# Pairing the query tiles of the first scores with the key tiles of the second scores in another order

## The chip, the cores and the metric

The kernel runs on one core of a Trainium2 chip. The metric is the device time of one execution in microseconds. Before the change the median of three runs is 2403.72 us (2395.87 to 2410.23).

## The reference

Two decoder layers on x of shape (4, 1024, 256), float32, each with self attention, cross attention and a feed-forward part, each followed by a layer norm of the residual sum. The change lies in the self attention of the first layer, which has 16 heads of width 16 and a causal mask:

```python
qkv = x @ w_in.T + b_in
q, k, v = (to_heads(t) for t in jnp.split(qkv, 3, axis=-1))      # (4, 16, 1024, 16)
scores = jnp.einsum('bhqd,bhkd->bhqk', q * scale, k) + causal_bias
attn = jax.nn.softmax(scores, axis=-1)
out = jnp.einsum('bhqk,bhkd->bhqd', attn, v)
x = _layernorm(x + (out.reshape(...) @ w_out.T + b_out))
```

## The kernel before, in words

The first stage of the kernel is this self attention, and all the rest (cross attention, feed-forward, second layer) follows behind it and is not touched. The stage is written out by hand for each engine as one loop over steps `k`; the engines meet only at semaphores.

The work comes in 16 groups: 4 batches times 4 groups of 4 heads. Each group has 8 query tiles and 8 key tiles of 128 rows. The scores are computed twice.

- The **first scores** (`first_scores`) have the queries on the partitions. They only serve to find the maximum of each row: VectorE (DVE) reduces them (line 717). Query tile j has (j+1)*128 columns for each head. Tiles 4 to 7 take one head at a time, 4 units; tiles 2 and 3 take two heads, 2 units; tiles 0 and 1 take all four heads in one unit.
- The **second scores** (`second_scores`) have the keys on the partitions and the maximum already taken off (three extra rows of the query operand hold it). ScalarE (ACT) turns them into exponentials (line 531). Key tile i has 1024 - 128*i columns for each head, in units of up to 512 columns: tiles 0 to 7 have 8, 8, 6, 5, 4, 4, 2 and 1 units.
- `values` multiplies the exponentials of a key tile with V, one call for each half of the queries (`c` is 1 or 0). Keys 4 to 7 have only the call for c = 1. It waits until ACT has made every exponential of its step.

Each step `k` of TensorE (PE) issues the first scores of one query tile of group k // 8, the second scores of one key tile of step s = k - 10, and the values of step s - 1. The key tiles go in the order `KEY_ORDER = (3, 2, 1, 0, 7, 6, 5, 4)`. The query tile of a step is given by `query_tile(k)`: 7 minus the key tile of the same step. So the pairs are, from k % 8 = 2 on, key 3 with query 4, key 2 with query 5, key 1 with query 6, key 0 with query 7, key 7 with query 0, key 6 with query 1, key 5 with query 2, key 4 with query 3. Query tiles of a group therefore go 2, 3, 4, 5, 6, 7, 0, 1.

Within a step the units are interleaved in `rounds`, as many as the longer of the two lists: each round issues one second unit and then its share of the first units. The values for c = 1 go into round 0 and those for c = 0 into round 1.

The first scores go through two slots of PSUM (`psA`): a unit waits until DVE has reduced the unit two before it. The second scores go through two slots of `psB`, freed by ACT. Every engine runs its list strictly in order, so a unit that waits for a slot holds up everything behind it on PE.

Some steps carry more: eight steps for each of batches 1 to 3 project queries and keys (`project_qk`, a psB slot, two ACT operations), eight project V (a psA slot, one DVE operation), eight project the output (a psA slot, five DVE operations). At k % 8 = 7 PE transposes the maxima of the finished group, DVE splits them in three parts (lines 647 to 651), and SyncE sends them through DRAM to the query operand; the second scores of that group begin three steps later. At k % 8 = 4 DVE takes, behind the first-score maxima of that step, the reciprocals of the softmax sums (line 683), which SyncE has sent through DRAM (lines 258 and 260).

In the text below a pair is named by its key tile and its query tile: key 0 / q7. A "clean" group is eight steps in a row without any projection.

Of the kernel before, what the change touches and what calls it, by code (L numbers as in the profile page):

```python
# [46 lines left out]
def decoder_kernel(nc, t, out):  # L47
    B, S, D = t["x"].shape
    K = t["ctxT"].shape[2]
    NT = S // P  # L50
# [119 lines left out]
    LEAD = 10  # L170
    UNITS = 8 * G * B
    KEY_ORDER = (3, 2, 1, 0, 7, 6, 5, 4)
    LAST = UNITS + LEAD

    def first_units(j):

        n = 1 if j >= 4 else 2 if j >= 2 else 4
        return [range(h, h + n) for h in range(0, 4, n)]

    def second_units(i):  # L180

        out = []
        for c in range(i // 4, NC):
            lo, hi = max(i * P, c * 512), (c + 1) * 512
            n = min(4, 512 // (hi - lo))
            out += [(range(h, h + n), lo, hi) for h in range(0, 4, n)]
        return out
# [4 lines left out]

    def query_tile(k):

        return NT - 1 - KEY_ORDER[(k - LEAD) % 8]

    def qk_unit(k):

        b, kk = k // 32 + 1, k % 32
        return (b, (kk - 2) // 2) if b < B and 2 <= kk <= 16 and kk % 2 == 0 else None  # L200
# [25 lines left out]
    with nc.Block() as block:  # L226
# [122 lines left out]
        def _(pe):  # L349
            na, nb = Tally(), Tally()  # L350

            def slot_a():
                if na.n >= 2:
                    pe.wait_ge(a_free, na.n - 1)
                return (na.up() - 1) % 2
# [31 lines left out]
            def first_scores(gg, heads, j):  # L387

                k = slot_a()
                w = (j + 1) * P  # L390
                for a, h in enumerate(heads):
                    at = a * (1024 // len(heads))
                    for lo in range(0, w, 512):
                        hi = min(w, lo + 512)
                        nc.tensor.matmul(psA[:, k, at + lo:at + hi], qst[0:QK_ROWS, gg % 3, h, j * P:(j + 1) * P],  # L395
                                         kst[0:QK_ROWS, gg % 3, h, lo:hi], start=True, stop=(hi != w))
                    last = nc.tensor.matmul(psA[:, k, at + w - P:at + w], identb[:, :], masku[:, :],  # L397
                                            start=False, stop=True)
                last.then_inc(a_full, 1)

            def second_scores(gg, heads, i, lo, hi):

                k = slot_b()
                for a, h in enumerate(heads):
                    at, diagonal = a * (hi - lo), lo == i * P
                    last = nc.tensor.matmul(psB[:, k, at:at + hi - lo], kst[0:MAX_ROWS, gg % 3, h, i * P:(i + 1) * P],  # L406
                                            qst[0:MAX_ROWS, gg % 3, h, lo:hi], start=True, stop=not diagonal)
                    if diagonal:
                        last = nc.tensor.matmul(psB[:, k, at:at + P], identb[:, :], maskl[:, :], start=False, stop=True)  # L409
                last.then_inc(b_full, 1)  # L410

            def values(gg, i, seen, c):

                lo, hi = max(i * P, c * 512), (c + 1) * 512
                if lo >= hi:
                    return
                pe.wait_ge(b_free, seen)
                if i == KEY_ORDER[0] and gg > 0:
                    pe.wait_ge(o_free, 2 * gg - 1 + c)
                b, g = gg // G, gg % G  # L420
                for h in range(4):
                    at = (4 * g + h) * (HD + 1)
                    last = nc.tensor.matmul(psO[32 * h:32 * h + 32, c, lo - c * 512:hi - c * 512],  # L423
                                            V[:, b % 2, i, at:at + 32],
                                            pbuf[:, i % 2, h, lo:hi], start=(i == KEY_ORDER[0]),
                                            stop=(i == (0, 4)[c]), tile_position=(0, 32 * h), skip_group_check=True)
                if c == 0 or i > 3:
                    last.then_inc(pv_done, 1)
# [9 lines left out]
            for k in range(LAST + 1):  # L438
                s = k - LEAD
                if k < UNITS and k % 8 == 0:  # L440
                    gg = k // 8
                    pe.wait_ge(stack_loaded[gg % 3], 192 * (gg // 3 + 1))
                if 0 <= s < UNITS and s % 8 == 0:
                    pe.wait_ge(maxrows_loaded, 16 * (s // 8 + 1))
                first = first_units(query_tile(k)) if k < UNITS else []
                second = second_units(KEY_ORDER[s % 8]) if 0 <= s < UNITS else []
                rounds = max(len(first), len(second))
                for u in range(rounds):
                    if u < len(second):
                        second_scores(s // 8, second[u][0], KEY_ORDER[s % 8], *second[u][1:])  # L450
                    for f in range(u * len(first) // rounds, (u + 1) * len(first) // rounds):
                        first_scores(k // 8, first[f], query_tile(k))
                    if u == 0 and s >= 1:
                        values((s - 1) // 8, KEY_ORDER[(s - 1) % 8], exps_at[s - 1], 1)
                    if u == 1 and s >= 1:
                        values((s - 1) // 8, KEY_ORDER[(s - 1) % 8], exps_at[s - 1], 0)
                exps_at[s] = nb.n
                if rounds == 0:
                    values((s - 1) // 8, KEY_ORDER[(s - 1) % 8], exps_at[s - 1], 1)
                if rounds < 2 and s >= 1:  # L460
                    values((s - 1) // 8, KEY_ORDER[(s - 1) % 8], exps_at[s - 1], 0)
                if qk_unit(k):
                    project_qk(*qk_unit(k))
                if k == LEAD - 1:
                    pe.wait_ge(consts_made, 3)
                if k == W_AT:
                    pe.wait_ge(summed, 2)
                    a = slot_a()
                    nc.tensor.matmul(psA[:, a, 0:2], ones[:, :], asum[:, :], start=True, stop=True).then_inc(a_full, 1)
                if k < UNITS and k % 8 == 7:  # L470
                    pe.wait_ge(a_free, na.n)
                    a = slot_a()
                    nc.tensor.transpose(psA[0:32, a, 0:P], negm[:, (k // 8) % 2, :, :].rearrange("p h j -> p (h j)"),
                                        ident[:, :]).then_inc(a_full, 1)
                if v_unit(k):
                    project_v(*v_unit(k))
                if out_unit(k):
                    project_out(*out_unit(k))
# [1136 lines left out]
    def finishing(s):  # L1615

        return s // 8 - 1 if 0 <= s // 8 - 1 < B else None
# [20 lines left out]
    for s in range(BEGIN, STEPS + 1):  # L1638
        e, f, m = finishing(s - 1), preparing(s), (s - 1) % 8
# [1403 lines left out]
```

## Time and profile before

| | |
|---|---|
| median of three runs | 2403.72 us |
| the profiled execution | 2410.23 us, span 2408.4 us |
| PE busy | 2086.6 us, 87% |
| DVE busy | 1446.7 us, 60% |
| ACT busy | 1214.8 us, 50% |
| granted TensorE clock, mean | 0.948 |
| exponentials, line 531, x608 | 330.1 us busy, 288.1 us idle ahead of them |
| maxima, line 717, x352 | 352.3 us busy, 187.9 us idle ahead of them |

The profiled execution is the longest of the three, 6.5 us above the median. The steps of the stage that the change touches run from 46 us to 788 us of the span. A busy time is the union of an engine's instructions. Matmuls overlap in the pipeline and their ends are modelled, so what a unit costs PE is read from the start of one matmul to the start of the next and not from its duration.

### The profile page before, as it was taken

Reading aid. Unit: us, or ns where it says so; the run is one execution under the profiler, and the core shown is the slowest. Engines: PE = TensorE matmul, PEld = TensorE weight load, DVE = VectorE, ACT = ScalarE, POOL = GpSimd, SP = SyncE. Lnnn points to the kernel's source line nnn. Section 1 sums busy time; section 2 is a strip of 40 time slices with the busy share of each in tenths; the row PEclk is TensorE's granted clock in tenths of the full one; section 3 lists DMA queues with packets and bytes.
Section 4 is the critical chain, followed back from the end, with each engine's and each line's share of the span. In section 5 each row is a group of like instructions: output and inputs, shape, how many; then the busy total and the mean of one; then the engine's idle time right before and its main releaser. Section 6 shows DMA issues by size and latency. Waiting matters only on the chain. (4 is left out here: it accounts for less than half of the span.)

```text
span 2408.4 us, 33268 instructions
## 1 busy us (share of the span) xinstructions
PE 2086.6 (87%) x11559; PEld 1184.7 (49%) x11586; DVE 1446.7 (60%) x2698; ACT 1214.8 (50%) x2773; POOL 767.5 (32%) x1082
## 2 busy tenths in 40 slices
PE   6888899889998689999999986989899967788887
PEld 3333344344343445565555554556566643445445
DVE  4665566466773265666887975565744345557645
ACT  2455445544646265566887860757532324354342
POOL 4251220220010200121543541574642322443333
PEclk8899899999999899999999998989999988899898
DMA  6445333433421200000110104100001166544320
GB/s 153 111 74 138 79 64 87 85 76 65 73 56 38 65 21 5 28 27 9 62 51 34 51 34 181 40 7 27 9 29 48 49 123 115 127 92 93 75 67 34
DMA packets 132520, 156.60 MB, mean 65 GB/s; under 512 B 36493, under 2 KB 102929, under 8 KB 132258
## 3 DMA queue, kind: packets, MB, share of 16 engines
q1 hardware_dynamic: 132354, 154.47, 26.8%
q8 instruction: 94, 1.54, 0.3%
q14 instruction: 72, 0.59, 0.1%
HBM read 107.55 MB, written 46.86 MB: 64 GB/s over the span
## 5 line engine op out<-in xcount | busy, mean ns | idle before, releaser
L531 ACT ACTIVATE pbuf_sb<-psB 128x512 f32<-128x512 f32 (+1 forms) x608 | 330.1, 573 | 288.1 <-PE psB L409 238.5
L717 DVE TENSOR_REDUCE negm_sb<-psA 128x1 f32<-128x640 f32 (+6 forms) x352 | 352.3, 1027 | 187.9 <-PE psA L397 180.7
L1258 ACT ACTIVATE pw_sb<-psA,nmx_sb 128x154 f32<-128x154 f32 x512 | 191.9, 389 | 133.6 <-DVE nmx_sb L1403 133.6
L406 PE MATMUL psB<-qst_sb,kst_sb 99*128 99x512 bf16 (+3 forms) x768 | 238.8, 341 | 16.8 <-issue 5.1
L395 PE MATMUL psA<-kst_sb,qst_sb 96*128 96x512 bf16 (+3 forms) x768 | 202.9, 341 | 23.8 <-DVE negm_sb L717 22.7
L1403 DVE TENSOR_REDUCE nmx_sb<-psA 128x4 f32<-128x616 f32 x128 | 101.9, 796 | 125.1 <-PE psA L1027 124.9
L423 PE MATMUL psO<-pbuf_sb,V_sb 128*32 128x512 f32 (+3 forms) x1536 | 166.8, 515 | 11.0 <-ACT OT_sb L517 8.9
L406 PEld LDWEIGHTS psB<-qst_sb,kst_sb 99*128 99x128 bf16 x768 | 76.3, 100 | 182.2 <-ACT pbuf_sb L531 129.1
L2919 DVE TENSOR_REDUCE negm_sb<-psA 128x2 f32<-128x320 f32 x256 | 116.1, 481 | 72.0 <-PE psA L2682 67.5
L2802 ACT ACTIVATE pb_sb<-psB 128x512 f32<-128x512 f32 x160 | 92.8, 601 | 131.8 <-PE psB L2692 128.6
L2449 DVE TENSOR_REDUCE nma_sb<-psA 128x1 f32<-128x1024 f32 x32 | 39.1, 1222 | 142.4 <-PE psA L2046 142.4
L980 PE MATMUL psO<-XT_sb,wq_x_sb 128*128 128x512 f32 x256 | 121.3, 597 | 0.0
L2682 PE MATMUL psA<-kst_sb,qst_sb 97*128 97x160 bf16 x512 | 82.7, 249 | 43.1 <-DVE negm_sb L2919 35.8
L2046 PE MATMUL psA<-qa_sb,ka_sb 128*128 128x512 f32 x256 | 118.2, 606 | 0.0
L980 PE MATMUL psO<-wo_x_sb,ox_sb 128*128 128x256 f32 x512 | 115.6, 379 | 1.7 <-DVE famw_sb L1489 0.9
L2046 PE MATMUL psO<-va_sb,pat_sb 128*128 128x256 f32 x512 | 115.9, 379 | 1.0 <-DVE pat_sb L2476 1.0
L568 POOL TENSOR_TENSOR OT_sb<-OT_sb,rden_sb 128x1024 f32<-128x1024 f32 x15 | 35.3, 2352 | 249.6 <-DMA rden_sb<-dens_dram 249.6
L395 PEld LDWEIGHTS psA<-kst_sb,qst_sb 96*128 96x128 bf16 x768 | 71.2, 102 | 78.7 <-DVE negm_sb L717 40.2
L554 POOL TENSOR_TENSOR q_sb<-q_sb,parts_sb 128x512 f32<-128x512 f32 x32 | 37.8, 1180 | 223.8 <-ACT parts_sb L511 223.6
L397 PE MATMUL psA<-masku_sb,identb_sb 128*128 128x128 bf16 x512 | 109.0, 227 | 0.0
L2046 PEld LDWEIGHTS psO<-va_sb,pat_sb 128*128 128x128 f32 x512 | 96.9, 190 | 22.6 <-issue 7.7
L1041 PE MATMUL psB<-ident_sb,pr_sb 128*128 128x128 f32 x512 | 83.6, 286 | 27.1 <-DVE pt_sb L1396 26.9
(308 smaller groups left out, 4568.9 us busy)
## 6 DMA issues: line engine op xcount, KB each, us to landing
qst_sb<-parts_dram SPq DMA_DIRECT2D x192, 128.0 KB, 4.6
rden_sb<-dens_dram SPq DMA_DIRECT2D x128, 128.0 KB, 2.6
parts_dram<-parts_sb SPq DMA_DIRECT2D x32, 384.0 KB, 2.9
kst_sb<-parts_dram SPq DMA_DIRECT2D x96, 128.0 KB, 7.5
x_dram<-X_sb SPq DMA_DIRECT2D x64, 128.0 KB, 1.7
y_dram<-yw_sb SPq DMA_DIRECT2D x16, 512.0 KB, 2.8
Y_sb<-y_dram SPq DMA_DIRECT2D x16, 512.0 KB, 9.1
parts_dram<-partsb_sb SPq DMA_DIRECT2D x16, 384.0 KB, 3.0
```

The costliest lines, as they stand in the source:

```text
L395: nc.tensor.matmul(psA[:, k, at + lo:at + hi], qst[0:QK_ROWS, gg % 3, h, j * P:(j + 1) * P], kst[0:QK_ROWS, gg % 3, h, lo:hi], start=True, ...
L397: last = nc.tensor.matmul(psA[:, k, at + w - P:at + w], identb[:, :], masku[:, :], start=False, stop=True)
L406: last = nc.tensor.matmul(psB[:, k, at:at + hi - lo], kst[0:MAX_ROWS, gg % 3, h, i * P:(i + 1) * P], qst[0:MAX_ROWS, gg % 3, h, lo:hi], st ...
L423: last = nc.tensor.matmul(psO[32 * h:32 * h + 32, c, lo - c * 512:hi - c * 512], V[:, b % 2, i, at:at + 32], pbuf[:, i % 2, h, lo:hi], sta ...
L531: nc.scalar.activation(pbuf[:, key % 2, heads[0]:heads[-1] + 1, lo:hi], psB[:, (nb.n - 1) % 2, 0:len(heads) * (hi - lo)] .rearrange("p (h ...
L717: nc.vector.tensor_reduce(out=negm[:, gg % 2, heads[0]:heads[-1] + 1, j], in_=psA[:, (na.n - 1) % 2, :].rearrange("p (h n) -> p h n", h=le ...
L980: last = nc.tensor.matmul(dst, lhsT(i), rhs(i), start=(i == 0), stop=(i == n - 1))
L1258: last = nc.scalar.activation(pw[:, m % 2, h, :], psA[:, m % 2, at:at + K], ACT.Exp, bias=nmx[:, m % 2, h:h + 1], accum_out=psx[:, m % 3, ...
L1403: nc.vector.tensor_reduce(out=nmx[:, m % 2, :].rearrange("p (b a) -> p a b", a=2), in_=psA[:, m % 2, :].rearrange("p (a n) -> p a n", a=2) ...
L2046: last = nc.tensor.matmul(dst, lhsT(i), rhs(i), start=(i == 0), stop=(i == n - 1))
L2802: nc.scalar.activation(pb1[:, v % 2, h, :], psB[:, (nb.n - 1) % 2, :], ACT.Exp).then_inc(b_free, 1)
L2919: nc.vector.tensor_reduce(out=negm1[:, gg % 2, 2 * half:2 * half + 2, j], in_=psA[:, 0, half * 512:half * 512 + 2 * KP].rearrange("p (a n) ...
```

## The change

`query_tile` gives the key tile itself and no longer 7 minus it. The pairs become key 3 / q3, key 2 / q2, key 1 / q1, key 0 / q0, key 7 / q7, key 6 / q6, key 5 / q5, key 4 / q4, and the query tiles of a group go 5, 4, 3, 2, 1, 0, 7, 6. Within a step, round u now issues first unit u and then second unit u, until each list is used up, and the first units are not spread any more. No instruction is added or removed. The semaphore counts that depend on the pairs (`a_slots`) follow by themselves.

```diff
     def query_tile(k):
 
-        return NT - 1 - KEY_ORDER[(k - LEAD) % 8]
+        return KEY_ORDER[(k - LEAD) % 8]
...
-                rounds = max(len(first), len(second))
-                for u in range(rounds):
+                for u in range(max(len(first), len(second))):
+                    if u < len(first):
+                        first_scores(k // 8, first[u], query_tile(k))
                     if u < len(second):
                         second_scores(s // 8, second[u][0], KEY_ORDER[s % 8], *second[u][1:])
-                    for f in range(u * len(first) // rounds, (u + 1) * len(first) // rounds):
-                        first_scores(k // 8, first[f], query_tile(k))
                     if u == 0 and s >= 1:
                         values((s - 1) // 8, KEY_ORDER[(s - 1) % 8], exps_at[s - 1], 1)
                     if u == 1 and s >= 1:
                         values((s - 1) // 8, KEY_ORDER[(s - 1) % 8], exps_at[s - 1], 0)
```

The order of PE in a clean group, at the end of the step of key 0 and the begin of that of key 7. Line 406 is a second unit, line 395 with 397 a first unit (409 and 397 add the mask), line 423 the values; in the changed file lines behind 460 have a number one lower. Before:

```order
L406 MATMUL psB<-qst_sb,kst_sb 128x512 [waits f_b_free] x2
L395 MATMUL psA<-kst_sb,qst_sb 128x512 [waits f_a_free]
L395 MATMUL psA<-kst_sb,qst_sb 128x512
L397 MATMUL psA<-masku_sb,identb_sb 128x128
L406 MATMUL psB<-qst_sb,kst_sb 128x512 [waits f_b_free] x2
L395 MATMUL psA<-kst_sb,qst_sb 128x512 [waits f_a_free]
L395 MATMUL psA<-kst_sb,qst_sb 128x512
L397 MATMUL psA<-masku_sb,identb_sb 128x128
L406 MATMUL psB<-qst_sb,kst_sb 128x128 [waits f_b_free]
```

The same place now:

```order
L423 MATMUL psO<-pbuf_sb,V_sb 32x384 [waits f_b_free]
L423 MATMUL psO<-pbuf_sb,V_sb 32x384 x3
L406 MATMUL psB<-qst_sb,kst_sb 128x512 [waits f_b_free]
L409 MATMUL psB<-maskl_sb,identb_sb 128x128
L406 MATMUL psB<-qst_sb,kst_sb 128x512 [waits f_b_free]
L409 MATMUL psB<-maskl_sb,identb_sb 128x128
L406 MATMUL psB<-qst_sb,kst_sb 128x512 [waits f_b_free] x4
L395 MATMUL psA<-kst_sb,qst_sb 128x512 [waits f_a_free]
L395 MATMUL psA<-kst_sb,qst_sb 128x512
L397 MATMUL psA<-masku_sb,identb_sb 128x128
L406 MATMUL psB<-qst_sb,kst_sb 128x128 [waits f_b_free]
```

The first units of 1024 columns that stood between the second units of key 0 have moved behind them; six second units follow each other with nothing between.

The order of PE in the step of key 7 (the values are those of key 0) and on to the next step. Before:

```order
L395 MATMUL psA<-kst_sb,qst_sb 128x128
L397 MATMUL psA<-masku_sb,identb_sb 128x128
L423 MATMUL psO<-pbuf_sb,V_sb 32x512 [waits f_b_free]
L423 MATMUL psO<-pbuf_sb,V_sb 32x512 x3
L423 MATMUL psO<-pbuf_sb,V_sb 32x512 [waits f_b_free]
L423 MATMUL psO<-pbuf_sb,V_sb 32x512 x3
L406 MATMUL psB<-qst_sb,kst_sb 128x256 [waits f_b_free]
```

Now:

```order
L423 MATMUL psO<-pbuf_sb,V_sb 32x512 [waits f_b_free]
L423 MATMUL psO<-pbuf_sb,V_sb 32x512 x3
L395 MATMUL psA<-kst_sb,qst_sb 128x512 [waits f_a_free]
L395 MATMUL psA<-kst_sb,qst_sb 128x512
L397 MATMUL psA<-masku_sb,identb_sb 128x128
L395 MATMUL psA<-kst_sb,qst_sb 128x512 [waits f_a_free]
L395 MATMUL psA<-kst_sb,qst_sb 128x512
L397 MATMUL psA<-masku_sb,identb_sb 128x128
L395 MATMUL psA<-kst_sb,qst_sb 128x512 [waits f_a_free]
L395 MATMUL psA<-kst_sb,qst_sb 128x384
L397 MATMUL psA<-masku_sb,identb_sb 128x128
```

The step ended with one small first unit of all heads and the two calls of values; it now has four units of 1024 columns, and the units of 896 columns of q6 follow at once.

The order of DVE from one split of the maxima to the next. Before:

```order
L717 TENSOR_REDUCE negm_sb<-psA 128x2 x4
L717 TENSOR_REDUCE negm_sb<-psA 128x1 x12
L683 RECIPROCAL dens_sb<-dens_sb 128x32
L679 TENSOR_TENSOR X_sb<-X_sb,bo_a_sb 128x2048
L717 TENSOR_REDUCE negm_sb<-psA 128x1 x4
L717 TENSOR_REDUCE negm_sb<-psA 128x4 x2
```

Now:

```order
L716 TENSOR_REDUCE negm_sb<-psA 128x1 x8
L716 TENSOR_REDUCE negm_sb<-psA 128x2 x4
L716 TENSOR_REDUCE negm_sb<-psA 128x4
L682 RECIPROCAL dens_sb<-dens_sb 128x32
L678 TENSOR_TENSOR X_sb<-X_sb,bo_a_sb 128x2048
L716 TENSOR_REDUCE negm_sb<-psA 128x4
L716 TENSOR_REDUCE negm_sb<-psA 128x1 x8
```

The reciprocals stood between the maxima of q6 and of q7, the two largest tiles; they now stand between those of q1 and of q0, the two smallest.

## Rows read from the trace of the kernel before

**Rows 1.** Busy times of the eight steps of a clean group, keys 3,2,1,0,7,6,5,4.

```profile
core 0: us, PE busy (x) PEld busy (x) DVE busy (x) ACT busy (x) POOL busy (x), PEclk, DMA share, GB/s
602.40:606.60 4.20, 3.85 (x28) 1.45 (x20) 3.24 (x5) 3.27 (x7) 0.00 (x0) 1.00 0.56 105
606.60:611.80 5.20, 4.81 (x42) 2.16 (x44) 3.19 (x5) 3.46 (x8) 0.00 (x0) 1.00 1.09 139
611.80:617.90 6.10, 6.00 (x44) 2.29 (x48) 4.59 (x6) 4.06 (x9) 0.00 (x0) 1.00 0.57 75
617.90:624.60 6.70, 6.60 (x52) 2.68 (x45) 5.09 (x6) 4.47 (x9) 0.17 (x1) 1.00 0.27 81
624.60:627.40 2.80, 2.80 (x33) 0.96 (x30) 1.27 (x2) 0.63 (x2) 2.19 (x1) 1.00 0.02 6
627.40:630.70 3.30, 1.98 (x31) 1.28 (x23) 1.58 (x3) 1.68 (x4) 0.00 (x0) 1.00 0.00 0
630.70:633.30 2.60, 2.60 (x28) 1.28 (x24) 2.06 (x5) 1.86 (x5) 0.00 (x0) 1.00 0.05 13
633.30:636.60 3.30, 3.30 (x34) 1.65 (x30) 2.26 (x3) 2.18 (x5) 0.00 (x0) 1.00 0.02 7
```

**Rows 2.** Timeline of PE in that group: start, length, instruction, idle time.

```profile
602.20 1.06 PE L423 MATMUL psO<-pbuf_sb,V_sb 128*32 128x512 f32 x8
...
603.19 0.39 PE L406 MATMUL psB<-qst_sb,kst_sb 99*128 99x512 bf16 x1
...
603.75 0.38 PE L406 MATMUL psB<-qst_sb,kst_sb 99*128 99x512 bf16 x1
...
603.97 0.44 PE L395 MATMUL psA<-kst_sb,qst_sb 96*128 96x512 bf16 x2
```

**Rows 3.** Timeline of ACT through the step of key 0.

```profile
617.84 0.60 ACT L531 ACTIVATE pbuf_sb<-psB 128x512 f32<-128x512 f32 x1 [0.18 <-PE psB L409]
619.20 0.60 ACT L531 ACTIVATE pbuf_sb<-psB 128x512 f32<-128x512 f32 x1 [0.76 <-PE psB L409]
620.85 3.36 ACT L531 ACTIVATE pbuf_sb<-psB 128x512 f32<-128x512 f32 x6 [1.06 <-PE psB L409]
624.52 0.60 ACT L531 ACTIVATE pbuf_sb<-psB 128x512 f32<-128x512 f32 x1 [0.30 <-PE psB L409]
```

**Rows 4.** Groups by form, 80 to 800 us, and the splitting of the maxima.

```profile
L717 DVE TENSOR_REDUCE negm_sb<-psA 128x1 f32<-128x1024 f32 x60 | 71.8, 1220 | 21.0 <-PE psA L397 19.9
L717 DVE TENSOR_REDUCE negm_sb<-psA 128x1 f32<-128x896 f32 x60 | 65.5, 1092 | 23.1 <-PE psA L397 21.2
...
L717 DVE TENSOR_REDUCE negm_sb<-psA 128x1 f32<-128x768 f32 x60 | 56.1, 955 | 37.4 <-PE psA L397 34.0
...
L717 DVE TENSOR_REDUCE negm_sb<-psA 128x1 f32<-128x640 f32 x60 | 45.7, 818 | 21.1 <-PE psA L397 21.0
...
664.88 0.28 DVE L647 CAST mpart_sb<-psA 32x128 bf16<-32x128 f32 x1 [0.38 <-PE psA L473]
...
665.75 0.28 DVE L651 TENSOR_TENSOR mpart_sb<-mrest_sb,mpart_sb 32x128 bf16<-32x128 f32 x1
```

**Rows 5.** Whole stretches: clean and other steps, eight with six V, eight with six outputs.

```profile
88.10:755.20 667.10, 602.37 (x4205) 281.08 (x4207) 411.26 (x550) 347.90 (x639) 139.27 (x128) 0.97 0.37 76
...
367.60:408.40 40.80, 38.13 (x285) 18.08 (x281) 25.09 (x33) 21.73 (x41) 2.35 (x1) 1.00 0.48 103
675.40:721.40 46.00, 43.33 (x309) 22.66 (x310) 34.64 (x61) 21.72 (x40) 7.88 (x15) 1.00 0.36 70
```

**Rows 6.** One of four late reciprocals: timeline, then busy times of that stretch.

```profile
230.78 0.50 SPq L258 DMA_DIRECT2D dens_dram<-OT_sb  x1
...
240.42 0.35 DVE L683 RECIPROCAL dens_sb<-dens_sb 128x32 f32<-128x32 f32 x1 [6.78 <-DMA dens_sb<-dens_dram]
...
241.91 1.03 PE L395 MATMUL psA<-kst_sb,qst_sb 96*128 96x512 bf16 x2 [2.71 <-DVE negm_sb L717]
...
241.00:246.00 5.00, 4.09 (x21) 2.44 (x22) 4.30 (x4) 1.27 (x3) 0.00 (x0) 0.51 0.48 157
```

More of the change, by code:

```diff
@@ L457, in _ @@
                 exps_at[s] = nb.n
-                if rounds == 0:
+                if max(len(first), len(second)) == 0:
                     values((s - 1) // 8, KEY_ORDER[(s - 1) % 8], exps_at[s - 1], 1)
-                if rounds < 2 and s >= 1:
+                if max(len(first), len(second)) < 2 and s >= 1:
                     values((s - 1) // 8, KEY_ORDER[(s - 1) % 8], exps_at[s - 1], 0)
```

## The prediction, made before the changed kernel was run

> **What bounds the kernel now.** I read the stretches of the stage first, then single steps, then the timelines of PE and ACT inside a step. The stage takes 667.1 us for 15 groups of eight steps, from 88.1 to 755.2 us; a clean group takes 34.2 us of it and is the unit of the sum (the eight steps of [rows 1]; the whole in [rows 5]). In seven of the eight steps PE is busy for nearly the whole step; only key 6 / q1 leaves it 1.3 us idle, ahead of the transpose [rows 1]. DVE is busy for 23.3 us and ACT for 21.6 us of the 34.2. The steps are very unequal: the heavy ones, keys 3, 2, 1, 0, take 4.2, 5.2, 6.1 and 6.7 us, the light ones, keys 7, 6, 5, 4, only 2.8, 3.3, 2.6 and 3.3.
>
> What PE needs can be worked out from starts. A second unit of 512 columns moves the next start by 0.22 us (603.75 to 603.97), the values of 512 columns by 0.99 us (602.20 to 603.19) [rows 2]. With 0.22 us for each 512 columns, masks of 128 included, and about 0.13 + 0.87 us for each 512 columns of values, the second scores of keys 3, 2, 1, 0, 7, 6, 5, 4 cost 1.3, 1.5, 1.8, 2.0, 0.45, 0.7, 0.9 and 1.1 us, and the first scores of q0 to q7 cost 0.44, 0.66, 0.88, 1.1, 1.3, 1.55, 1.75 and 2.0 us. With the values (9.4 us, and 0.14 us of switching ahead of each of 12 calls) a clean group asks 30.5 us of PE. So before is bound by PE to within 3.7 us a group. The pairing gives PE most to do when ACT and DVE have most, and the three finish a step together.
>
> **The change, part by part.** Nothing is added and PE's 30.5 us stay. What moves is the work of DVE against that of ACT. ACT's work goes with the key tile and DVE's with the query tile. Now DVE's four large tiles fall into the light steps and its four small ones into the heavy steps. With two slots on each side and PE strictly in order, an engine can't work ahead by more than two units, so each half of the group runs at the pace of its slower engine.
>
> *Light steps (key 7 / q7, 6 / q6, 5 / q5, 4 / q4).* DVE has 4 x 1.220 + 4 x 1.092 + 4 x 0.955 + 4 x 0.818 = 16.3 us of maxima, and 1.15 us of splitting in between (664.88 to the end of 665.75) [rows 4]. That is 17.5 us. PE's own work there is 4.7 + 2.9 + 3.15 + 3.35 = 14.1 us. Walking the order unit by unit (a unit is ready 0.2 us behind its last start, a freed slot is used 0.05 us later) I find DVE waiting another 1.8 us: 0.9 and 0.4 us behind the two calls of values in the step of key 7, about 0.3 us for the transpose, the rest at its begin. About 0.3 us is given back, as the last two maxima run into the step of key 3 and the splitting runs beside PE. The step lengths of PE come out at 5.7, 5.5, 4.3 and 3.5 us, together 19.0 us, where 12.0 us stood (2.8 + 3.3 + 2.6 + 3.3). That is +7.0 us.
>
> *Heavy steps (key 3 / q3, 2 / q2, 1 / q1, 0 / q0).* The large first units leave. Does the step get shorter? The row of ACT answers: in the step of key 0 the exponentials start at 617.84, 619.20 and 620.85, and then six take 3.36 us, 0.56 us each, although q7 stood between them [rows 3]. So ACT was at its own pace already there. The first two gaps belong to the two calls of values, which PE runs while ACT has one unit. In the new order the first gap is 0.14 + 0.99 + 0.28 = 1.4 us, the second 0.14 + 0.78 + 0.28 = 1.2 us, then 3.36 us, and about 0.4 us until the first unit of the next step, 6.4 us where 6.7 stood. In the same way key 1 comes to 5.6 (6.1 before) and key 2 to 5.2 (5.2); key 3 comes to 4.3 (4.2), since the second first unit of q3, 0.55 us, now stands ahead of the second unit that ACT waits for. With the boundaries put at PE's starts the four make 21.8 us where 22.2 stood. That is -0.4 us.
>
> *A clean group* is then 40.8 us, +6.6 us. From k = 10 to 127 there are 118 steps, 14.75 groups, so +97 us. Bounds: below, the light half can't fall under 17.5 us less two maxima that run over, 1.6 us, so 15.9 or +3.9; the heavy half not under 19 us (27 exponentials of 0.56 us and four gaps behind values), or -3.2. Together +0.7 a group, +10 us. Above, if each of some 12 hand-overs costs 0.25 us more than I put, +9.6 a group, +142 us. I take the middle, where the walk ends.
>
> *The projections* cost less than before, as PE now has idle time. Before, the 667.1 us hold 154 us over 15 clean groups. Six V add 40.8 - 34.2 = 6.6 us, 1.1 each; six outputs add 46.0 - 34.2 = 11.8 us, 2.0 each [rows 5]. Over the stage these are 24 x 1.1 + 24 x 2.0 = 74 us, which leaves 80 us for 20 projections of queries and keys and the four late reciprocals. Now a V costs about 0.7 (0.4 us of DVE and a hand-over). An output costs about as much as before, 2.1, as it also gives DVE some 2 us. A projection of queries and keys costs 2.2 in keys 3 and 1, where ACT waits for it, 1.3 in key 5 and 0.7 in key 7, 1.6 in the mean. That is 17 + 50 + 32 = 99 us.
>
> *The late reciprocals.* Four times (k % 32 is 4 or 12 in two batches) the sums are stored late, at 230.78 us in the first case, and DVE stands 6.78 us until 240.42 with the maxima of q7 behind it. PE waits 2.71 us for DVE ahead of one matmul, and after that stall the granted clock of 241 to 246 us is 0.51, the level of 1.2 GHz [rows 6]. With the new order q1 is ahead of the reciprocals and q0 behind them. DVE begins to wait earlier, but PE can go on through q0 and the first unit of q7, about 14 us, before it needs DVE. I leave 9 us for all four (two of them with the 2.2 us of bias addition behind) and 6 us for what else there is, one wait for the input of a batch above all. The extras are then 99 + 15 = 114 instead of 154, -40 us, with bounds of -10 and -70.
>
> *Ends.* In steps 0 to 9 there are only first scores; the order 5, 4, 3, 2, 1, 0, 7, 6, 5, 4 has three more us of maxima than 2, 3, 4, 5, 6, 7, 0, 1, 2, 3: +3. The last ten steps have only second scores and stay. The rest of the kernel, from 788 us on, isn't touched.
>
> *Sum.* 97 - 40 + 3 = +60 us. The profiled execution, 2410.2 us, would become 2470; from the median of 2403.7, which is 6.5 us lower, it is 2464.
>
> **The rivals.**
>
> *The balanced step.* Each pair now asks the same of PE in its scores, 2.35 us, and if PE stayed the bound, the even steps would close the 3.7 us of waits: -3.7 x 14.75 = -55 us, and some 20 us less for projections and late reciprocals, 2330 us. For it speaks that PE is what bounds before. Against it speaks DVE's 17.5 us against PE's 14.1 in the light steps [rows 4], which two slots can't carry over, and that ACT already ran at 0.56 us a unit [rows 3]. It decides if the light half stays below 14.5 us. 0.06.
> The Trainium skill (Perfetto Trace Analysis, Optimization Strategy) says that where the most-contended engine changes over time, interleaving the regimes may help; by that rule this rival would be the likeliest. Rows 1 show no such change over time before the change, so I don't follow it.
>
> *No change that can be told.* The waits are smaller than I walked (+3 a group, +44) and the projections give back 40 to 55 us: 2392 to 2416. Speaks for it that PE has 10 us of idle time a group to hide them in; against it that 17.5 us of DVE are a sum of durations and not of waits. 0.13.
>
> *The clock.* PE now waits about 1 us several times in each light step. If that pulled the clock down as the 5 us stall did [rows 6], PE's 14.1 us of the light steps would become 28 and replace the 19: +9 a group, 133 us more, 2600 us; a part of the groups would give 2530. Against it: key 6 / q1 has PE idle for 1.3 of 3.3 us and the clock stays 1.00 [rows 1]. 0.05.
> The Trainium skill (TensorE: Matmul & The Clock Gate, A second HAM failure mode: psum-queue depth-cycling) tells of a kernel that went idle briefly and often while it cycled through PSUM and whose clock went up and down for it. The new light steps look like that; the row of key 6 doesn't show it.
>
> *My forecast*, DVE's half and ACT's half one after the other, with the gains at projections and reciprocals: 0.76, with its own range of 2420 to 2510.
>
> **How the numbers follow.** What can be told from no change here is about 0.5%, 12 us, so 2392 to 2416. Faster takes the balanced step and a little of the forecast's lower side, 0.07. Same takes 0.11 (most of the second rival). Slower has 0.82: the rest of the forecast, the upper edge of the second rival and the clock. The range of 2412 to 2512 goes from the edge of the second rival to a base of +9 a group.
>
> **What would show it.** Clean steps, from first exponential to first exponential: key 7 at 5.5, key 6 at 5.3, key 5 at 4.3 and key 4 at 4.0 us; keys 3, 2, 1, 0 at 4.3, 5.2, 5.6 and 6.4. Waits of first units for DVE should rise from some 40 us to over 100, and fall mostly into keys 7 to 5. The idle time of DVE ahead of its maxima should stand in keys 3 to 0. The waits of DVE for the late sums stay or grow, but the clock should no longer fall behind them. I am wrong if keys 7 to 4 together stay under 16 us, if keys 3 to 0 fall under 20 us, or if the stage before 88 us or after 788 us takes another length.

## The result and the profile after

The changed kernel takes 2463.55 us (median of four runs, 2461.2 to 2466.6) against 2405.59 us before: a ratio of 1.0251 with a 95% interval of 1.0226 to 1.0276, +58 us where +60 was forecast. The profiled execution has a span of 2470.6 us, 62 us more than that of before. It is longer than all four timed executions, as that of before was the longest of its three. So differences between two profiled executions below can differ by some us from those of the medians.

The page of the changed kernel, busy times first, then the two groups of the stage (out<-in, count | busy, mean ns | idle time ahead, releaser):

```profile
PE 2108.0 (85%) x11586; PEld 1180.7 (48%) x11586; DVE 1446.1 (59%) x2698; ACT 1215.5 (49%) x2773; POOL 767.3 (31%) x1082
...
L530 ACT ACTIVATE pbuf_sb<-psB 128x512 f32<-128x512 f32 (+1 forms) x608 | 330.8, 573 | 343.5 <-PE psB L409 318.5
L716 DVE TENSOR_REDUCE negm_sb<-psA 128x1 f32<-128x768 f32 (+6 forms) x352 | 347.4, 1022 | 135.6 <-PE psA L397 132.9
```

The work of DVE and ACT is what it was. ACT's idle time ahead of exponentials went from 288.1 to 343.5 us, up by 55 us, about the loss. DVE's idle time ahead of maxima went down from 187.9 to 135.6 us. DVE waits less and ACT waits more: the place of DVE in the chain has changed.

The same eight steps of a clean group as in [rows 1], by windows of the changed kernel (columns as there):

```profile
636.00:640.30 4.30, 3.58 (x24) 1.22 (x19) 2.40 (x3) 3.06 (x6) 0.00 (x0) 1.00 0.58 106
640.30:645.80 5.50, 4.76 (x42) 2.18 (x46) 1.72 (x3) 3.44 (x7) 0.00 (x0) 1.00 1.09 145
645.80:651.30 5.50, 4.73 (x40) 1.65 (x40) 0.98 (x1) 4.01 (x8) 0.00 (x0) 1.00 0.49 67
651.30:657.50 6.20, 5.39 (x41) 1.84 (x43) 1.43 (x3) 4.44 (x9) 0.05 (x1) 1.00 0.32 87
657.50:663.00 5.50, 4.67 (x40) 1.52 (x32) 4.30 (x5) 0.65 (x2) 2.31 (x1) 1.00 0.00 0
663.00:668.10 5.10, 3.33 (x34) 1.58 (x27) 4.65 (x7) 1.72 (x4) 0.00 (x0) 1.00 0.01 3
668.10:672.10 4.00, 3.60 (x32) 1.59 (x28) 3.97 (x7) 1.94 (x5) 0.00 (x0) 1.00 0.05 14
672.10:676.20 4.10, 4.03 (x39) 1.97 (x35) 3.44 (x5) 2.35 (x5) 0.00 (x0) 1.00 0.00 0
...
636.00:657.50 21.50, 18.47 (x139) 6.89 (x138) 6.53 (x8) 14.96 (x29) 0.05 (x1) 1.00 0.61 101
657.50:676.20 18.70, 15.62 (x126) 6.66 (x122) 16.36 (x21) 6.66 (x13) 2.31 (x1) 1.00 0.01 4
```

The last two rows are the heavy and the light half. The light half, keys 7, 6, 5, 4, takes 18.7 us and DVE is busy for 16.36 of them; before it took 12.0 us. The heavy half takes 21.5 us where it took 22.2, and DVE is busy for 6.53 us in it. Before, by the sums of [rows 1], DVE was busy for 16.1 us and ACT for 15.3 us of the heavy half's 22.2 us, and for 7.2 and 6.4 us of the light half's 12.0. Both sides were large together and small together, and PE was busy for 21.3 and 10.7 us.

Inside the light half, DVE's timeline (start, length, instruction, idle time ahead of it and its releaser):

```profile
656.97 1.23 DVE L716 TENSOR_REDUCE negm_sb<-psA 128x1 f32<-128x1024 f32 x1 [4.72 <-PE psA L397]
659.03 1.23 DVE L716 TENSOR_REDUCE negm_sb<-psA 128x1 f32<-128x1024 f32 x1 [0.83 <-PE psA L397]
660.62 6.35 DVE L716 TENSOR_REDUCE negm_sb<-psA 128x1 f32<-128x1024 f32 x6 [0.36 <-PE psA L397]
```

The two short waits are the two calls of values, put at 0.9 and 0.4 us and measured at 0.83 and 0.36. After them six maxima follow without a gap: DVE sets the pace. The third maximum starts 3.65 us behind the first, and the wait of 4.72 us ahead of the first is the idle time of the heavy half.

ACT through the step of key 0, to compare with [rows 3]:

```profile
651.34 0.60 ACT L530 ACTIVATE pbuf_sb<-psB 128x512 f32<-128x512 f32 x1 [0.21 <-PE psB L409]
652.67 0.60 ACT L530 ACTIVATE pbuf_sb<-psB 128x512 f32<-128x512 f32 x1 [0.73 <-PE psB L409]
653.83 3.24 ACT L530 ACTIVATE pbuf_sb<-psB 128x512 f32<-128x512 f32 x6 [0.57 <-PE psB L409]
657.49 0.60 ACT L530 ACTIVATE pbuf_sb<-psB 128x512 f32<-128x512 f32 x1 [0.42 <-PE psB L409]
662.95 0.60 ACT L530 ACTIVATE pbuf_sb<-psB 128x512 f32<-128x512 f32 x1 [4.86 <-PE psB L409]
```

The six exponentials take 3.24 us where they took 3.36, although the 1024-column units of q7 are gone from between them. Only the second gap is shorter (1.16 us from start to start, before 1.65). Behind key 7's exponential, the last row but one, ACT stands idle for 4.86 us: ACT's share of the loss.

**One thing stands out that nothing in the forecast has.** At the end of the third group of first scores PE waits for DVE, and DVE for something that has no row of its own:

```profile
165.53 7.09 POOL L610 TENSOR_SCALAR wv_x_sb<-wv_x_sb 128x2048 f32<-128x2048 f32 x1
165.73 6.96 DVE L649 CAST mpart_sb<-mrest_sb 32x128 bf16<-32x128 f32 x1
...
172.70 5.36 POOL L612 TENSOR_SCALAR w2q_sb<-wv_x_sb 128x2048 bf16<-128x2048 f32 x1
172.73 3.75 DVE L650 TENSOR_TENSOR mpart_sb<-mrest_sb,mpart_sb 32x128 bf16<-32x128 f32 x1
...
177.40 0.82 PE L395 MATMUL psA<-kst_sb,qst_sb 96*128 96x512 bf16 x2 [10.45 <-DVE negm_sb L716]
```

A cast of 32 x 128 elements takes 6.96 us. The same instruction takes 0.21 us at its shortest among the 16 of the stage. It starts just behind an instruction of GpSimd (POOL) and ends with it. The step of key 5 there (k = 24) takes 17.2 us, 13 us more than in the clean group. How hard the two meet differs from one execution to the next: in the other profiled executions with the new pairs, below, this step takes between 8.0 and 17.2 us where nothing was done about it.

The granted clock is 1.00 in all eight windows above, but not in the whole stage. In six other groups it falls to 0.50 (1.2 GHz) for 3.4 us in the step of key 6, behind waits of PE for DVE that are short. One of them, with the 7.1 us ahead of it, and then the whole stretch from the first exponential to the last, now and before:

```profile
367.80:374.90 7.10, 4.74 (x35) 2.68 (x34) 6.33 (x10) 1.68 (x3) 0.79 (x2) 1.00 0.00 0
374.90:378.30 3.40, 3.38 (x9) 2.70 (x10) 1.38 (x5) 0.00 (x0) 0.00 (x0) 0.50 0.04 7
...
86.60:846.80 760.20, 649.99 (x4357) 284.25 (x4355) 411.88 (x548) 369.98 (x679) 141.43 (x129) 0.96 0.32 67
88.10:788.40 700.30, 629.94 (x4369) 288.54 (x4367) 413.76 (x552) 369.16 (x679) 141.62 (x129) 0.96 0.35 73
```

The longest of PE's waits in these 7.1 us is the one at their end, 1.38 us. Longer falls stand at the wait of 10.45 us above (13.7 us) and near the end of the stage (20.5 us). The kernel before has falls too, behind its late sums above all, and the mean over the stretch is 0.96 in both, so the clock as a whole doesn't account for the loss.

### The profile page after: what moved, and what is told of

It reads as the page before. It is cut to its first block and busy times, and to the rows that moved or that the text cites. A ratio compares the mean times of both kernels' runs of the same rounds, so it can differ in the third digit from the quotient of the medians.

```text
span 2470.6 us, 33295 instructions
## 1 busy us (share of the span) xinstructions
PE 2108.0 (85%) x11586; PEld 1180.7 (48%) x11586; DVE 1446.1 (59%) x2698; ACT 1215.5 (49%) x2773; POOL 767.3 (31%) x1082
## 5 line engine op out<-in xcount | busy, mean ns | idle before, releaser
L530 ACT ACTIVATE pbuf_sb<-psB 128x512 f32<-128x512 f32 (+1 forms) x608 | 330.8, 573 | 343.5 <-PE psB L409 318.5
L716 DVE TENSOR_REDUCE negm_sb<-psA 128x1 f32<-128x768 f32 (+6 forms) x352 | 347.4, 1022 | 135.6 <-PE psA L397 132.9
L395 PEld LDWEIGHTS psA<-kst_sb,qst_sb 96*128 96x128 bf16 x768 | 60.9, 99 | 165.0 <-DVE negm_sb L716 100.7
```

The source lines that it names most:

```text
L530: nc.scalar.activation(pbuf[:, key % 2, heads[0]:heads[-1] + 1, lo:hi], psB[:, (nb.n - 1) % 2, 0:len(heads) * (hi - lo)] .rearrange("p (h ...
L716: nc.vector.tensor_reduce(out=negm[:, gg % 2, heads[0]:heads[-1] + 1, j], in_=psA[:, (na.n - 1) % 2, :].rearrange("p (h n) -> p h n", h=le ...
```

## Experiments

All are timed against runs of the kernel before on the same chip, whose median was 2402.2 to 2402.6 us. The step lengths below are from the start of a step's first exponential to that of the next.

### The two halves of the change, one at a time

The first keeps the old pairs and takes the new order within the step:

```diff
 def query_tile(k):
-    return KEY_ORDER[(k - LEAD) % 8]
+    return NT - 1 - KEY_ORDER[(k - LEAD) % 8]
```

> One half of the change alone: the old pairs (key 0 with q7, key 7 with q0), but within a step the new order, first unit u ahead of second unit u. Theory (the pairing carries the loss, the order within a step is a side matter): close to the kernel before. In the heavy steps the first two gaps of ACT grow by about one first unit, 0.3 to 0.5 us in each of four steps, of which PE, which is the bound there, takes back most by the end of the step: +0.5 to +1.5 us a group, +7 to +22 us, about 2418 us. Rival (the loss comes from giving up the spread of the first units over the rounds): close to the changed kernel, 2450 us or more, with steps of key 7 and key 6 still at 3 us and those of keys 3 to 0 longer by 4 us together.

Measured: 2416.47 us, ratio 1.0058 (1.0042 to 1.0075), +14 us. In its clean group the heavy half takes 24.2 us (before 22.2) and the light half 11.7 (12.0). As the windows show it, with all clocks at 1.00:

```profile
606.40:630.60 24.20, 21.83 (x161) 8.72 (x157) 16.24 (x18) 15.37 (x29) 2.27 (x1) 1.00 0.56 89
630.60:642.30 11.70, 10.75 (x104) 5.18 (x100) 7.14 (x11) 6.40 (x13) 0.07 (x1) 1.00 0.03 6
```

So the order within a step costs 1.7 us in a clean group with the old pairs. By the order of the list, the large first units now all stand in the first four rounds, ahead of the second units that ACT waits for, and the last four second units of key 0 stand alone; no run separates this cause. But few groups are clean. In the profiled executions four groups with projections of V or of outputs take 0.4 to 0.5 us less than before, and the loss stands above all in the four groups with late sums, 9.7 us together: their steps of key 0 take 13.6 to 15.8 us instead of 10.2 to 12.8.

The second takes the new pairs and keeps the old rounds:

```diff
 def query_tile(k):
-    return NT - 1 - KEY_ORDER[(k - LEAD) % 8]
+    return KEY_ORDER[(k - LEAD) % 8]
```

> The other half alone: the new pairs, but the old rounds, second unit first and the first units spread. Theory (pairing): 2455 to 2470 us, the light steps (keys 7, 6, 5, 4) together at about 18.5 us as in the changed kernel; key 3 may gain 0.1 to 0.2 us, as its second first unit stands later. Rival (order): 2400 to 2420 us.

Measured: 2458.3 us, ratio 1.0238 (1.0223 to 1.0253), +56 us. The pairs alone make nearly all of the loss. Its groups with six V take 44.1 us against 44.7 of the changed kernel, and key 3 is at 3.8 us against 4.35, half a microsecond better and not 0.1 to 0.2. The heavy half of its clean group takes 20.7 us (21.5). But its light half takes 20.4 us and not the 18.5 expected, and the clean group as a whole 41.1 us against 40.1. The granted clock falls there, and in the changed kernel it doesn't:

```profile
656.00:661.00 5.00, 3.07 (x24) 1.31 (x24) 5.00 (x6) 1.67 (x3) 0.00 (x0) 1.00 0.01 3
661.00:667.80 6.80, 6.30 (x30) 3.07 (x31) 4.42 (x9) 1.96 (x4) 0.00 (x0) 0.50 0.04 8
```

Ahead of the fall PE is busy for 3.07 of 5 us and DVE for all of it; PE's single waits there are 0.28 to 0.49 us, and one of 1.38 us stands at the fall. Two edits of +14 and +56 us give +58 together, so the costs don't add: with the new pairs the order moves time between the halves and leaves the sum nearly where it is.

### What bounds the light half: less work for DVE

```diff
 in_=psA[:, (na.n - 1) % 2, :].rearrange("p (h n) -> p h n", h=len(heads))
-[:, :, 0:(j + 1) * P]
+[:, :, 0:(j + 1) * P // (2 if j >= 4 else 1)]
```

> The changed kernel, in which the maxima of query tiles 4 to 7 are taken over the first half of the columns only, so that DVE has about 9 us instead of 16.3 us of maxima in the light steps. Theory (DVE is the bound of the light steps): these steps fall from 18.5 us to PE's 14.1 us and about 1.5 us of waits, -3 us a group, -45 us, about 2418 us (2405 to 2435), while keys 3 to 0 stay at 21.5 us. Rival (the light steps are long because of the hand-overs between PE, the values and the slots, not because of DVE's work): less than -12 us, over 2450 us.

The kernel leaves out half of the columns of these maxima. Measured: 2419.05 us, ratio 1.0068 (1.0051 to 1.0084), 44 us less than the changed kernel. The two rows are the light and the heavy half of its clean group:

```profile
622.90:638.50 15.60, 14.59 (x126) 6.78 (x122) 10.21 (x21) 6.61 (x12) 2.06 (x1) 1.00 0.02 5
601.40:622.90 21.50, 18.47 (x139) 6.88 (x135) 6.53 (x8) 14.99 (x29) 0.29 (x1) 1.00 0.60 101
```

The light half falls from 18.7 to 15.6 us, -3.1 us, the heavy half stays at 21.5 to the tenth. The light half is DVE's, and with DVE out of the way PE takes over: it is busy for 14.59 of the 15.6 us.

### What bounds the heavy half: less work for ACT

```diff
 for heads, lo, hi in second_units(key):
     act.wait_ge(b_full, nb.up())
+    if gg > 0 and key <= 3:
+        hi = lo + (hi - lo) // 2
     nc.scalar.activation(pbuf[:, key % 2, heads[0]:heads[-1] + 1, lo:hi], ...)
```

> The changed kernel, in which from the second group on the exponentials of key tiles 0 to 3 cover only the first half of each unit's columns. Theory (ACT is the bound of the heavy steps behind the two calls of values): the spacing of the exponentials falls from 0.56 to about 0.45 us, some 20 units a group, -2 us a group, -25 to -35 us, about 2433 us, all of it in keys 3 to 0. Rival (PE bounds the heavy steps, as before the change): no difference, 2460 us. Both leave the light steps alone.

The kernel leaves out half of these exponentials, and its output is not that of the reference. Measured: 2440.93 us, ratio 1.0164 (1.0149 to 1.0179), 23 us less than the changed kernel, where 25 to 35 were expected. Heavy and light half:

```profile
618.90:638.10 19.20, 17.57 (x139) 6.89 (x135) 6.54 (x8) 9.59 (x29) 0.00 (x0) 1.00 0.64 101
638.10:656.80 18.70, 15.63 (x126) 6.66 (x122) 16.36 (x21) 6.67 (x13) 2.34 (x1) 1.00 0.05 16
```

The heavy half loses 2.3 us in this group, as expected, and 2.1 to 2.3 us in each of 14, 30 us together; the light half of the clean group stays. Of this, 10.5 us are lost again in four steps of key 7, those behind the late sums: 8.3, 12.1, 8.6 and 12.2 us where the changed kernel has 6.6, 8.4, 6.8 and 8.9. There DVE waits for the sums, and PE in turn for DVE:

```profile
294.34 0.35 DVE L684 RECIPROCAL dens_sb<-dens_sb 128x32 f32<-128x32 f32 x1 [13.28 <-DMA dens_sb<-dens_dram]
...
297.62 1.03 PE L395 MATMUL psA<-kst_sb,qst_sb 96*128 96x512 bf16 x2 [3.94 <-DVE negm_sb L718]
```

The steps of keys 1 and 0 are what hides this wait. When they get shorter, part of it comes out. This was not in what I wrote down ahead of the run. The profiled executions differ by 33 us and not by 23: in this one the step of key 5 at k = 24 takes 8.0 us instead of 17.2, as GpSimd and DVE meet there less.

### The late sums

[Rows 6] show one of four places where DVE stands for the reciprocals' input with q7 behind it. The new pairs were said to hide it. In the changed kernel DVE waits longer at the same place, and PE doesn't stop:

```profile
259.04 0.35 DVE L682 RECIPROCAL dens_sb<-dens_sb 128x32 f32<-128x32 f32 x1 [12.11 <-DMA dens_sb<-dens_dram]
```

Busy times behind it, by window:

```profile
259.00:264.00 5.00, 5.00 (x38) 1.99 (x36) 4.25 (x5) 1.05 (x2) 0.00 (x0) 1.00 0.42 112
```

12.11 us of waiting instead of 6.78, PE busy for the whole of the 5 us behind it, and the granted clock at 1.00 (2.4 GHz) where it was 0.51 (1.2 GHz) behind PE's wait in the kernel before. Behind the second of the four places PE does wait for DVE, 1.56 us ahead of one matmul, and the clock stays at 1.00.

To price the place, the reciprocals go one step later in DVE's list, in the kernel before and in the changed one:

```diff
-if early_groups(k - 1) is not None:
-    reciprocals(early_groups(k - 1))
+if early_groups(k - 2) is not None:
+    reciprocals(early_groups(k - 2))
```

> The kernel before with DVE's reciprocals of the softmax sums one step later in its list, behind the maxima of q7 and no longer between those of q6 and q7. Theory (four times the late sums hold q7 back and cost about 5 us each with the low clock behind them, and the new pairs hide that): -12 to -20 us, about 2390 us, the steps of key 0 in the first and second group of a batch fall from 10.2 and 12.5 us to about 7, and the granted clock doesn't fall behind them. Rival (the wait is moved by a step and stalls q0 or the step after as much): within 5 us of before.

Measured: 2412.78 us, ratio 1.0035 (1.0019 to 1.005), 8 to 11 us slower than before and not 12 to 20 us faster. Neither of the two theories gives such a loss. The four steps of key 0 did fall, from 10.2, 12.5, 10.6 and 12.8 to 5.7 us each. The trace shows where it was lost again, above all at two other places:

```profile
215.40 0.29 PE L406 MATMUL psB<-qst_sb,kst_sb 99*128 99x128 bf16 x1 [8.64 <-DMA qst_sb<-max_dram]
...
344.57 2.35 POOL L568 TENSOR_TENSOR OT_sb<-OT_sb,rden_sb 128x1024 f32<-128x1024 f32 x1 [11.09 <-DMA rden_sb<-dens_dram]
...
347.91 0.41 DVE L673 TENSOR_SCALAR X_sb<-X_sb,mv_sb,rstd_sb 128x256 f32<-128x256 f32 x1 [6.14 <-POOL rstd_sb L575]
...
350.96 0.40 PE L473 MATMUL psA<-ident_sb,negm_sb 128*32 128x128 f32 x1 [4.84 <-DVE negm_sb L717]
```

In the output steps GpSimd first waits for the scaled reciprocals and only then makes the deviations that DVE waits for, and PE waits for DVE ahead of the transpose: three steps of key 6 (k = 55, 87, 119) take 10.0 to 10.6 us instead of 5.0. And in the first batch the 13 transfers of later weights on SyncE's queue begin later, as that queue waits for the reciprocals, and the maxima's rows behind them come later: 8.64 us of PE in one wait. This chain is read from the order of SyncE's list and its times.

> The changed kernel with the reciprocals one step later, behind the maximum of q0. Theory (the new pairs already hide the late sums): within 5 us of the changed kernel, 2458 to 2468 us. Rival (they still cost several us each): 2450 us or less.

Measured: 2465.92 us, ratio 1.0261 (1.0234 to 1.0288), within 3 us of the changed kernel. The steps of key 7 in the two late groups with the bias addition fall from 8.4 and 8.9 to 6.6 us, so the late sums still cost some 4 us there in the changed kernel. In the profiled executions the next three groups give 4.2 us back, above all in their steps of keys 6 and 5. The sums are hidden to a large part, not wholly.

Then the same edit in the kernel before only where k % 32 is 4 or 12. These are the four late places and three more, k = 100, 108 and 132, where the sums are not late:

```diff
-if early_groups(k - 1) is not None:
-    reciprocals(early_groups(k - 1))
+late = (k - 1) % 32 in (4, 12)
+if late and early_groups(k - 2) is not None:
+    reciprocals(early_groups(k - 2))
+if k % 32 not in (4, 12) and early_groups(k - 1) is not None:
+    reciprocals(early_groups(k - 1))
```

> The kernel before with the reciprocals one step later only at the four places where the sums are late (k % 32 is 4 or 12, and so moved to 5 or 13) and nowhere else. Theory (moving them everywhere won some 25 us at the late places and lost it twice: behind the weights' transfers at k = 33, where PE waited 8.64 us for the maxima's rows, and in three output steps at k % 32 = 23, where GpSimd waited 11.09 us for the scaled sums and DVE and PE behind it): the gain alone stays, -18 to -27 us, about 2380 us; key 0 at 5.7 to 6 us in the first and second group of a batch, keys 4 and 6 as before. Rival (the late sums cost what they cost wherever they stand): within 6 us of before.

Measured: 2385.3 us, ratio 0.9928 (0.991 to 0.9946), -17 us, just short of the 18 to 27 expected. At the place of [rows 6] DVE now has, without a wait ahead of the reciprocals:

```profile
232.94 3.65 DVE L717 TENSOR_REDUCE negm_sb<-psA 128x1 f32<-128x1024 f32 x3 [0.70 <-PE psA L397]
236.50 0.34 DVE L683 RECIPROCAL dens_sb<-dens_sb 128x32 f32<-128x32 f32 x1
```

The four steps of key 0 fall from 10.2, 12.5, 10.6 and 12.8 to 5.7 us, 23 us together, and the profiled executions differ by 26 us where the medians differ by 17. So the four late sums cost the kernel before some 4 to 7 us each, and this is about what the new pairs could win back. The three other places are no gain: behind k = 108 PE waits 1.84 us for GpSimd's scaled outputs, and the step of key 5 takes 7.9 us instead of 4.8. The run is faster than both kernels.

### GpSimd and the splitting of the maxima

```diff
 def quantise(step):
...
+    if step == 3:
+        pool.wait_ge(maxparts_made, 3)
```

> The changed kernel, in which the second half of GpSimd's quantising of the feed-forward weights starts only when DVE has split the maxima of the third group. In the changed kernel two of the four short operations of that splitting took 6.96 and 3.75 us instead of 0.2 and 0.3 while GpSimd worked on weights, and ACT stood 11.3 us. Theory (DVE's short operation waits for GpSimd's): -8 to -11 us, about 2454 us, both operations back at 0.2 and 0.3 us. Rival (the wait came from something else at that place): no difference, the long operation stays.

Measured: 2458.14 us, ratio 1.0228 (1.0203 to 1.0253), 5 us less than the changed kernel. That is less than the 8 to 11 expected, and the two intervals overlap, so a gain in time is not shown. On the mechanism the trace is plain: with GpSimd's work moved off, the 16 casts take

```profile
L651 DVE CAST mpart_sb<-mrest_sb x16: 214/214/217, 71.3 to 794.8; 32x128 bf16<-32x128 f32 x16
```

(minimum, median and maximum in ns), the longest was 6964 before, and the step of key 5 falls from 17.2 to 5.0 us. In the profiled executions the span falls by 16 us, more than expected, and in the medians by 5. The profiled execution of the changed kernel met the wait at its full 17.2 us; that the timed ones mostly met it shorter would fit both numbers and is not shown.

> The kernel before with both: the reciprocals one step later and the second half of the quantising behind the third splitting. Theory: the gain of the first (12 to 20 us) and another 2 to 4 us, since before one of these operations took 3.19 us instead of 0.22: about 2387 us, faster than both kernels. Rival: no more than the first alone.

This one is the kernel before with the first, unselective shift of the reciprocals and the same edit on GpSimd. Measured: 2413.76 us, ratio 1.0052 (1.0032 to 1.0071): no better than the shift alone, and not the 2387 us expected. The edit could not win what the theory asked of it. It holds back only GpSimd's second half of the weights, and in the kernel before the cast of 3.19 us stands beside the last instruction of the first half. In the last run below, which has the edit too, it is still there (in the run here, as in the one with the shift alone, the cast comes ahead of that instruction and takes 0.21 us):

```profile
156.62 5.37 POOL L615 TENSOR_SCALAR w1q_sb<-wk_x_sb 128x2048 bf16<-128x2048 f32 x1
...
158.67 3.40 DVE L652 CAST mpart_sb<-mrest_sb 32x128 bf16<-32x128 f32 x1
```

### A version that is faster than both

The last adds to the selective shift the edit on GpSimd and issues the transfers of later weights at another step:

```diff
-if k == 31:
+if k == 60:
     late_weights()
```

> The same, with the second half of the quantising behind the third splitting of the maxima and the 13 transfers of later weights issued at k = 60 instead of k = 31, so that the maxima's rows of the fourth group don't stand behind them. Theory: another 2 us for the quantising and 3 to 5 us at k = 33 and 34, about 2375 us. Rival: the transfers only move their cost to k = 60, and it is not faster than the run before it.

Measured: 2381.08 us, ratio 0.991 (0.9889 to 0.9931), -22 us against before, where 2375 us was expected, and -82 us against the changed kernel. The distance to the run with the selective shift alone is 4 us, and the two intervals overlap: that the two added edits win anything is not shown. The cast of 3.40 us above shows that the one on GpSimd misses its aim here.

## Why the prediction was right, point by point

The mechanism held: the two halves of the group, DVE's and ACT's, came out as forecast, and each is shown by a run. Several of the smaller terms missed, and two of them offset each other.

- *PE bounds before, and the pairing keeps the three engines level.* The new pairs alone cost 56 us with no instruction added. That PE bounds the kernel before is read from [rows 1], where it is busy for 31.9 of 34.2 us; no run takes work off PE there.
- *Light half, +7.0 us.* Measured +6.7 (18.7 against 12.0). Key 7 came at 5.45 us (5.5 forecast), key 6 at 5.06 (5.3), key 5 at 4.02 (4.3), key 4 at 4.14 (4.0). That DVE is the cause is shown by halving its work: -3.1 us there and 0.0 in the heavy half.
- *Heavy half, -0.4 us.* Measured -0.7 (21.5 against 22.2). Keys 3, 2, 1, 0 came at 4.35, 5.46, 5.50 and 6.16 us (4.3, 5.2, 5.6, 6.4 forecast). That ACT sets the pace there is shown by halving its work: -2.3 us there and 0.0 in the light half.
- *A clean group, +6.6 us, +97 us in all.* Measured 40.2 against 34.2 by the windows, +6.0, or 88 us over 14.75 groups. The term was 9 us too large.
- *Projections.* A V costs (44.7 - 40.2)/6 = 0.75 us (0.7 forecast). An output costs (52.5 - 40.2)/6 = 2.05 (2.1). Four projections of queries and keys add 7.3 us to the group from k = 34, with the late sum's share in it, 1.8 each (1.6).
- *Extras of the whole stage.* Forecast 114 instead of 154 us. Measured 724.9 - 15 x 40.2 = 122 us. This step missed by 8 us, and the profiled execution has a term of that size: DVE's two short operations behind GpSimd's, 10.7 us, in no term of mine. Before, the same place held one of 3.19 us. It offset the 9 us that the clean groups were too high; that the sum came out within 2 us is luck to that extent.
- *Late sums.* They are hidden for the most part, the clock no longer falls right behind them, and their price in the kernel before is 17 us by the medians of the selective shift and 23 us by its steps of key 0. I had left 9 us for them; the two steps of key 7 show about 4 us.
- *PE's waits for DVE.* They were to rise from some 40 to over 100 us. By the rows of the weight loads of the first units, 34.8 us became 96.6: the direction and nearly the size.
- *Ends.* I had put +3 us for the first ten steps. The first exponential comes at 86.6 us and not at 88.1: this term had the wrong sign in the profiled execution. Among all runs with the order of before it lies between 84.0 and 88.1, so 3 us can't be told from nothing there. The rest behind the stage, 1623.8 against 1620.0 us, moved by 4 us, and between 1620 and 1625 in all the runs here.
- *The rivals.* The balanced step asked for less than 14.5 us in the light half; it took 18.7. The prediction read a rule for this rival that speaks against it. The Trainium skill (Perfetto Trace Analysis, Optimization Strategy) says that where the most-contended engine changes over time, interleaving the regimes may help. Here it was the change that made two regimes, one bound by DVE and one by ACT, where the old pairs give both engines their large work in the same steps and leave PE the busiest in nearly all of them. By that rule it is the new pairs that ask for another interleaving, and the run of the new pairs alone, +56 us, agrees. The clock rival is out as the account of the loss, since the mean over the stage is 0.96 in both kernels. But it is not out as a thing that happens: the new pairs do bring falls to 0.50 in steps of key 6, in six groups of the changed kernel and, with the old order, in the clean group too. The signs that the Trainium skill tells of another kernel (TensorE: Matmul & The Clock Gate, A second HAM failure mode: psum-queue depth-cycling), short idle stretches and a clock that goes up and down, are there in these groups and not in the clean group of the changed kernel.

## What to carry to other kernels

When engines are coupled by two buffers and strict order, as here, add up for each step the slowest engine, not for each engine the whole: pairing so that PE's work is even made DVE bound one half of the group and ACT the other, and cost 6 us of 34. Pair large with large when both sides grow with the same work on PE. And price a wait where it stands: a wait of 7 us for the sums cost 4 to 7 us at one place of DVE's list and, at 12 us, 0 to 2 us at another, and an edit that moves it everywhere can lose at a third place what it wins at four.

## What the runs showed of the hardware that was not expected

A short DVE operation can take as long as a GpSimd instruction that runs beside it: 6.96 us instead of 0.21 for a cast of 32 x 128 elements from SBUF to SBUF, while GpSimd's instruction of 7.09 us ran, and 3.75 us instead of 0.28 for a subtraction with both inputs in SBUF. The two operations ahead of these, which read PSUM, took 0.28 us as always. With GpSimd's work moved away all 16 casts took 0.21 us. The Trainium skill (SBUF — State Buffer, Who interferes with whom) says that GpSimd and VectorE share one pair of ports as an exclusive lock, which VectorE needs in its two-port modes and with two inputs in SBUF. The cast ends within 0.1 us of the GpSimd instruction, as that would have it; in which mode it runs no row shows. The subtraction doesn't fit a lock held to the end: it ended at 176.48 us, 1.6 us ahead of the GpSimd instruction that started beside it. The same came in the run with the new pairs and the old order, where a subtraction of 4.61 us ended some 2.5 us ahead of a GpSimd instruction of 7.09 us.

The granted clock does not follow the longest single wait of PE. It was 0.51 behind the stall before the change. It stayed at 1.00 through the changed kernel's clean group, where PE waits for DVE four times for 0.2 to 1.4 us, and it fell to 0.50 in the clean group of the run with the old order, where the waits are of the same size (0.3 to 1.4 us) and PE was busy for 3.07 of the 5 us ahead of the fall. What decides between the two no run here shows.
